# Experts' up-projections as three fp32r products in a fused attention and expert kernel

**Trace summary.** How to read it: one execution, slowest core, us unless ns; L and a number is a source line. 1 busy time by engine, 2 the same in 40 slices (tenths; PEclk the granted TensorE clock), 3 DMA queues, 4 the chain that set the end, 5 groups by cost and what they waited for, 6 DMA issues and landing times.

```text
span 1332.5 us, 22008 instructions
## 1 busy us (share of the span) xinstructions
PE 1311.6 (98%) x8720; PEld 694.7 (52%) x8720; DVE 893.8 (67%) x1024; ACT 864.7 (65%) x1052; POOL 1175.0 (88%) x537
## 2 busy tenths in 40 slices
PE   7999999999999999999999999999999999999998
PEld 5555545454545545554555555454545455454565
DVE  5767667676766676676767676766767676734654
ACT  6676766666767667676767666666767676674331
POOL 2399999999999999999999999999999999979443
PEclk9899999999999999999999999999999999999999
DMA  8010202020100102020201002020202010004231
GB/s 208 7 42 1 49 1 49 1 48 1 40 10 8 41 2 48 1 49 1 48 1 32 17 1 48 2 48 1 49 1 48 1 32 18 1 1 64 71 97 56
DMA packets 31960, 41.53 MB, mean 31 GB/s; under 512 B 4298, under 2 KB 15186, under 8 KB 31858
## 3 DMA queue, kind: packets, MB, share of 16 engines
q1 hardware_dynamic: 31714, 40.13, 12.6%
q10 hardware_dynamic: 144, 0.00, 0.0%
HBM read 13.70 MB, written 1.11 MB: 11 GB/s over the span
## 4 chain that ended last, share of the span: by engine, by line
PE 94%; DVE 3%; ACT 2%; issue 0%; DMA 0%; SPq 0%; ACTq 0%; DVEq 0%
PE ps L1254 36%; PE ps L1177 13%; PE ps L1230 9%; PE ps L1236 9%; PE ps L1233 9%; PE ps L1154 4%; PE ps L450 2%; PE ps L1280 2%; PE ps L464 2%; PE ps L1158 2%; PE ps L465 2%; PE ps L1267 2%; PE ps L1242 1%; DVE peak_parts L975 1%; DVE ps L1001 0%
## 5 line engine op out<-in xcount | busy, mean ns | idle before, releaser
L818 ACT ACTIVATE probs<-ps 128x1024 f32<-128x1024 f32 x512 | 498.6, 1032 | 78.0 <-PE ps L1236 73.4
L975 DVE TENSOR_REDUCE peak_parts<-ps 128x2 f32<-128x1024 f32 x297 | 362.1, 1223 | 243.7 <-PE ps L1177 242.0
L1254 PE MATMUL ps<-probs,v_sb 128*64 128x512 f32 x2048 | 522.8, 606 | 0.0
L903 POOL TENSOR_TENSOR acc<-acc,probs 128x1024 f32<-128x1024 f32 x192 | 458.9, 2390 | 32.9 <-ACT probs L818 31.2
L903 POOL TENSOR_TENSOR acc_odd<-acc_odd,probs 128x1024 f32<-128x1024 f32 x192 | 459.7, 2394 | 0.0
L760 ACT COPY peak_copy<-ps 128x1024 f32<-128x1024 f32 x215 | 218.6, 1017 | 247.5 <-PE ps L1177 169.5
L985 DVE TENSOR_REDUCE peak_parts<-peak_copy 128x2 f32<-128x1024 f32 x215 | 260.6, 1212 | 34.1 <-ACT peak_copy L760 34.1
L1254 PEld LDWEIGHTS ps<-probs,v_sb 128*64 128x64 f32 x2048 | 123.9, 136 | 157.4 <-issue 116.9
L1230 PE MATMUL ps<-q_hi,d_hi 64*128 64x512 f32 x512 | 202.3, 395 | 2.2 <-ACT probs L818 2.2
L1230 PE MATMUL ps<-q_hi,d_swap_hi 64*128 64x512 f32 x512 | 202.2, 395 | 0.0
L1236 PE MATMUL ps<-q_hi,d_swap_lo 64*128 64x512 f32 x512 | 201.2, 393 | 0.0
(11 more groups left out here) (161 smaller groups left out, 1495.9 us busy)
## 6 DMA issues: line engine op xcount, KB each, us to landing
k_swap_hi<-k_hi SPq DMA_DIRECT2D x64, 128.0 KB, 2.3
d_swap_hi<-d_hi SPq DMA_DIRECT2D x64, 128.0 KB, 2.3
d_swap_lo<-d_lo SPq DMA_DIRECT2D x64, 128.0 KB, 2.3
q_hi<-weights_dram SPq DMA_DIRECT2D x8, 256.0 KB, 3.3
q_lo<-weights_dram SPq DMA_DIRECT2D x8, 256.0 KB, 3.3
k_hi<-weights_dram SPq DMA_DIRECT2D x8, 256.0 KB, 3.2
k_swap_hi<-weights_dram SPq DMA_DIRECT2D x8, 256.0 KB, 3.1
probs<-in_L_ffn_w_dram SPq DMA_DIRECT2D x2, 512.0 KB, 5.3
```

The costliest lines, as they stand in the source:

```text
L818: act.activation(probs[:, kt % PROBS, :], ps[:, 2 * place:2 * place + 2, :].rearrange("p a b -> p (a b)"), ACT.Exp, scale=SCALE).then_inc( ...
L903: pool.tensor_tensor(total, total, probs[:, kt % PROBS, :], ALU.add).then_inc(added, 1)
L975: dve.tensor_reduce(peak_parts[:, :, i // STRETCHES, i % STRETCHES], ps[:, bank:bank + 2, :], AX.X, ALU.max).then_inc(peak_free, 1)
L1254: mm = pe.matmul(ps[at:at + HEAD_DIM, PV_BANK, :], v_sb[:, p, chunk_of(kt) * HEAD_DIM:(chunk_of(kt) + 1) * HEAD_DIM], probs[:, kt % PROBS, ...
```

**Starting point.**

- median of 3 runs: 1332.51 us (1332.23 to 1333.54)
- profiled execution, its own time: 1334.4 us
- its span: 1332.5 us
- TensorE busy: 1311.6 us (98%)
- VectorE, ScalarE, GpSimd busy: 893.8, 864.7, 1175.0 us
- first product up, last product down's end: 1226.4, 1329.0 us
- granted TensorE clock from 1200 to 1320 us: 1.00
- 1290 to 1300 us: busy TensorE, VectorE, ScalarE, GpSimd: 10.00, 5.37, 2.13, 4.65 us of 10
- GpSimd's product of 128x512 (`weighted`): 1.27 us
- ScalarE's table load: 1.28 us

**Task.**

```python
h = _layernorm(x) * (1 + cb) + sb
scores = sigmoid(h @ gate_w.T); _, sel = top_k(scores + expert_bias, 2)
routed = h[tok_idx] * scores_sorted[:, None]
for e in range(8):
    hid = silu(routed @ w1[e].T) * (routed @ w3[e].T)
    out_r = out_r + where(expert_ids == e, hid @ w2[e].T, 0)
shared = silu(h @ sw1.T) * (h @ sw3.T) @ sw2.T
out = shared.at[tok_idx].add(out_r * scores_sorted[:, None])
x = x + gb * out
```

**Change tried.** The weights w1 and w3 and the turned tokens are each split in a part rounded to fp32r and what that leaves. An up product becomes three fp32r products. The token weight no longer multiplies the tokens ahead of the product: VectorE multiplies the w1 half of the result by it, and the inner product is multiplied by the weight's square, which ScalarE computes and GpSimd applies (VectorE for the first two routed items). The splits are done in the last head. `inner_w` has three buffers and the down products lag by two items; the last head's sums, its output projection, and the late norm and gate move a few items later; the last group's shared expert becomes the last item.

```diff
+    {..., 27: [("turn", 0), ("turn", 1)],
+     28: [("split w1", 0), ("split w1", 1), ("split w1", 2)], 31: [("turn", 2), ("left", 0), ("left", 1)]},
+    {2: [("left", 2)], 3: [("logits", 0)], 4: [("gate", 0)],
+     17: [("split w3", 0), ("split w3", 1), ("split w3", 2)], 19: [("weights", 0), ("weights", 1), ("weights", 2)]},
...
-    + [(2, EXPERTS)] + [(1, e) for e in range(EXPERTS)] + [(3, EXPERTS)] \
-    + [(g, e) for g in (2, 3) for e in range(EXPERTS)]
+    + [(2, EXPERTS)] + [(1, e) for e in range(EXPERTS)] \
+    + [(g, e) for g in (2, 3) for e in range(EXPERTS)] + [(3, EXPERTS)]
...
-SUM_AFTER, INVERT_AFTER, SCALE_AFTER, PROJECT_AFTER, ADD_AFTER = 4, (4, 5), 6, 7, 7
-STATS_AFTER, ROOT_AFTER, RSTD_AFTER, NORM_AFTER = 8, 9, 9, 10
-GATE_AFTER = (14, 15, 16, 17)
-LATE_AFTER = {11: ("turn", 3), 13: ("logits", 1), 18: ("weights", 3)}
+SUM_AFTER, INVERT_AFTER, SCALE_AFTER, PROJECT_AFTER, ADD_AFTER = 4, (4, 5, 6, 7), 8, 10, 10
+STATS_AFTER, ROOT_AFTER, RSTD_AFTER, NORM_AFTER = 11, 12, 12, 13
+GATE_AFTER = (17, 18, 19, 20)
+LATE_AFTER = {14: ("turn", 3), 16: ("logits", 1), 22: ("weights", 3)}
+LAST_LEFT_AFTER = 15
...
 # TensorE
+def up(bank, hi, left, g, signal):
+    pe.matmul(bank, hi, h_hi[g], start=True, stop=False)
+    pe.matmul(bank, left, h_hi[g], start=False, stop=False)
+    pe.matmul(bank, hi, h_lo[g], start=False, stop=True).then_inc(signal, 1)
+pe.wait_ge(w_left, 6)
 for m in range(ITEMS):
-    pe.matmul(banks(m)[0], w1T[:, e, :], rhs, start=True, stop=True)
-    pe.matmul(banks(m)[1], w3T[:, e, :], rhs, start=True, stop=True).then_inc(ups, 1)
+    pe.wait_ge(h_left, g + 1)
...
+    up(banks(m)[0], up_weights("w1", e), w1_lo[:, e, :], g, first_ups)
+    up(banks(m)[1], up_weights("w3", e), w3_lo[:, e, :], g, ups)
...
-    if m >= 1:
-        down(m - 1)
+    if m >= 2:
+        down(m - 2)
...
 # ScalarE
 if kind == "turn":
-    act.activation(hT[:, cols], job.ps, ACT.Identity, scale=mod[:, 4:5],
+    act.activation(hT[:, cols], job.ps, ACT.Identity, scale=mod[:, 4:5], bias=mod[:, 3:4])
+    act.activation(h_hi[i], job.ps, ACT.Identity, scale=mod[:, 4:5],
                    bias=mod[:, 3:4]).then_inc(tail_free, 1)
...
+    act.activation(weight_sq[routed(m) % 2], token_weight[e], ACT.Square).then_inc(squared, 1)
...
-    act.activation(silu_sb[m % 2], banks(m)[0], ACT.Silu).then_inc(silued, 1)
+    act.activation(silu_sb[m % 2], scaled[m % 2] if m in ROUTED else banks(m)[0],
+                   ACT.Silu).then_inc(silued, 1)
+    if m + 1 in ROUTED:
+        square(m + 1)
...
+if kind in ("split w1", "split w3"):
+    act.wait_ge(peak_free, UNITS * PEAK_PAIRS)
+    for at, hi in hi_parts(name, i):
+        ins = act.copy(hi, w[:, at, :])
+    ins.then_inc(w_rounded, 1)
 # GpSimd
-weigh_tokens(pool, m, weighted_ready)
+for m in POOL_ITEMS:
+    pool.tensor_tensor(inner_w[m % 3], inner[m % 2], weight_sq[routed(m) % 2],
+                       ALU.mult).then_inc(inner_w_pool, 1)
 # VectorE
+    dve.tensor_tensor(h_lo[g], hT[:, g * BANK:(g + 1) * BANK], h_hi[g], ALU.subtract).then_inc(h_left, 1)
...
+    if m in ROUTED:
+        dve.tensor_tensor(scaled[m % 2], banks(m)[0], token_weight[e], ALU.mult).then_inc(scaled_ready, 1)
...
     dve.tensor_tensor(inner[m % 2], silu_sb[m % 2], banks(m)[1], ALU.mult).then_inc(inner_ready, 1)
-    dve.wait_ge(inner_ready, m + 1)
-    dve.tensor_tensor(inner_w[m % 2], inner[m % 2], token_weight[e], ALU.mult).then_inc(inner_w_ready, 1)
...
+    for at, hi in hi_parts(name, i):
+        ins = dve.tensor_tensor(lo[:, at, :], w[:, at, :], hi, ALU.subtract)
+    ins.then_inc(w_left, 1)
```

More of the change, by code:

```diff
@@ L63 @@
     {5: [("stats", 0)], 9: [("stats", 1)], 13: [("stats", 2)], 15: [("root", 0)], 17: [("rstd", 0)],
-     18: [("norm", 0)], 22: [("norm", 1)], 26: [("norm", 2)], 27: [("turn", 0), ("turn", 1)], 31: [("turn", 2)]},
-    {3: [("logits", 0)], 4: [("gate", 0)], 19: [("weights", 0), ("weights", 1), ("weights", 2)]},
+     18: [("norm", 0)], 22: [("norm", 1)], 26: [("norm", 2)], 27: [("turn", 0), ("turn", 1)],
+     28: [("split w1", 0), ("split w1", 1), ("split w1", 2)], 31: [("turn", 2), ("left", 0), ("left", 1)]},
+    {2: [("left", 2)], 3: [("logits", 0)], 4: [("gate", 0)],
+     17: [("split w3", 0), ("split w3", 1), ("split w3", 2)], 19: [("weights", 0), ("weights", 1), ("weights", 2)]},
 )
@@ L154, in build @@
         w3T = sb("w3T", [P, EXPERTS + 1, HID])
+        w1_lo = sb("w1_lo", [P, EXPERTS + 1, HID], F32R)
+        w3_lo = sb("w3_lo", [P, EXPERTS + 1, HID], F32R)
+        shared_hi = sb("shared_hi", [P, 2, HID], F32R)
         w2T = sb("w2T", [P, EXPERTS + 1, DIM])
@@ L378, in two, with up_weights, hi_parts @@
             return [buf[:, 0:BANK], buf[:, BANK:2 * BANK]]
-        weighted = two(acc[:, 0, :])
+        scaled = two(acc[:, 0, :])
         silu_sb = two(v_sb[:, 0, :])
-        inner = two(probs[:, 0, :])
-        inner_w = two(probs[:, 1, :])
+        inner = [peak_copy[:, i, :] for i in (0, 1)]
+        weight_sq = two(k_raw[:, 0:2 * BANK])
+        inner_w = two(probs[:, 0, :]) + two(probs[:, 1, :])[:1]
         x_out = two(probs[:, 4, :])
+        def up_weights(name, e):
+            buf, n = (k_hi, 0) if name == "w1" else (k_swap_hi, 1)
+            return buf[:, 1, e * HID:(e + 1) * HID] if e < EXPERTS else shared_hi[:, n, :]
+        def hi_parts(name, i):
+            buf, n = (k_hi, 0) if name == "w1" else (k_swap_hi, 1)
+            routed_only = slice(3 * i, min(3 * i + 3, EXPERTS))
+            parts = [(routed_only, buf[:, 1, routed_only.start * HID:routed_only.stop * HID].rearrange(
+                "p (e d) -> p e d", d=HID))]
+            return parts + [(slice(EXPERTS, ALL), shared_hi[:, n:n + 1, :])] * (3 * i + 3 > EXPERTS)
+        h_hi = [buf[:, 0, 0:BANK] for buf in (d_hi, d_lo, d_swap_hi, d_swap_lo)]
+        h_lo = [buf[:, 0, BANK:2 * BANK] for buf in (d_hi, d_lo, d_swap_hi, d_swap_lo)]
         greater = wqT[:, :].rearrange("p (b e j) -> p b e j", e=EXPERTS, j=EXPERTS)
@@ L401, in build @@
         weights_loaded = [sem(f"weights_loaded{e}") for e in range(EXPERTS)]
-        weighted_first, weighted_ready = sem("weighted_first"), sem("weighted_ready")
-        ups, silued, inner_ready, inner_w_ready = sem("ups"), sem("silued"), sem("inner_ready"), sem("inner_w_ready")
+        w_rounded, w_left, h_left = sem("w_rounded"), sem("w_left"), sem("h_left")
+        first_ups, ups, scaled_ready, silued, squared = (sem(n) for n in ("first_ups", "ups", "scaled_ready", "silued", "squared"))
+        inner_ready, inner_w_dve, inner_w_pool = sem("inner_ready"), sem("inner_w_dve"), sem("inner_w_pool")
         downs, out_ready = sem("downs"), sem("out_ready")
@@ L417, in build, with weighed @@
         LAST_OF = [max(m for m in range(ITEMS) if SEQUENCE[m][0] == g) for g in range(GROUPS)]
-        FIRST_WEIGHED = ROUTED[:3]
+        DVE_ITEMS = [m for m in range(ITEMS) if m not in ROUTED[2:]]
+        POOL_ITEMS = ROUTED[2:]
         def routed(m):
             return ROUTED.index(m)
-        SUM_AFTER, INVERT_AFTER, SCALE_AFTER, PROJECT_AFTER, ADD_AFTER = 4, (4, 5), 6, 7, 7
-        STATS_AFTER, ROOT_AFTER, RSTD_AFTER, NORM_AFTER = 8, 9, 9, 10
-        GATE_AFTER = (14, 15, 16, 17)
-        LATE_AFTER = {11: ("turn", 3), 13: ("logits", 1), 18: ("weights", 3)}
[L431 to L439, removed]
+        def weighed(eng, m):
+            if m in DVE_ITEMS:
+                eng.wait_ge(inner_w_dve, DVE_ITEMS.index(m) + 1)
+            else:
+                eng.wait_ge(inner_w_pool, POOL_ITEMS.index(m) + 1)
+        SUM_AFTER, INVERT_AFTER, SCALE_AFTER, PROJECT_AFTER, ADD_AFTER = 4, (4, 5, 6, 7), 8, 10, 10
[3 more added lines that the diff above has]
+        LAST_LEFT_AFTER = 15
         def ffn_pe(pe, tail_job, sum_last, project_last):
@@ L447, in down @@
                     pe.wait_ge(out_ready, g - 1)
-                pe.wait_ge(inner_w_ready, m + 1)
+                weighed(pe, m)
                 for k in range(4):
-                    mm = pe.matmul(ps[:, 6 + g % 2, k * P:(k + 1) * P], inner_w[m % 2][:, k * P:(k + 1) * P],
+                    mm = pe.matmul(ps[:, 6 + g % 2, k * P:(k + 1) * P], inner_w[m % 3][:, k * P:(k + 1) * P],
                                    w2T[:, e, :], start=(m == FIRST_OF[g] and k == 0),
@@ L469, in ffn_pe @@
                     project_last()
-                if m >= 1:
-                    down(m - 1)
+                if m >= 2:
+                    down(m - 2)
                 if m in LATE_AFTER:
                     tail_job(*LATE_AFTER[m])
+            down(ITEMS - 2)
             down(ITEMS - 1)
@@ L501, in ffn_act, with square @@
         def ffn_act(act):
+            def square(m):
+                g, e = SEQUENCE[m]
+                act.wait_ge(weights_loaded[e], 16 * (g + 1))
+                earlier_items = [n for n in ROUTED if n < m and routed(n) % 2 == routed(m) % 2]
+                if earlier_items:
+                    weighed(act, earlier_items[-1])
```

(87 more changed lines are left out.)

**Effect.** About level: a run takes 0.31% less time than it did.

The changed kernel takes 1329.22 us (median of 10 runs, 1322.6 to 1330.8) against 1332.27 us before (10 runs, 1330.87 to 1334.06). The ratio is 0.9969, with an interval of 0.996 to 0.9978: it is faster, by 3.1 us between the medians (the interval of the ratio stands for 2.9 to 5.3 us), where 11.5 were forecast.

The account below looks back on a forecast made before the run. The prediction took TensorE as the limit from about 1226 us on. A gain of 13 us in the stage of items less 1.5 us in the last head gave 1321 us, range 1316.5 to 1327.5 us.

Parts of the forecast that it names:

- an fp32r pass of 512 columns takes 0.22 to 0.23 us and an item 2.2 to 2.3: Stage of items, TensorE: six full-height fp32r passes take 1.30 to 1.40 us instead of 1.72, an item 2.2 to 2.3.
- this takes 11.5 to 15 us off the stage of items: Stage of items: shorter items save 11.5 to 15 us over 36 items; the net sum used 13.
- no other engine takes over in the stage: Stage of items: VectorE's two 0.69 us products, ScalarE's two operations and GpSimd's 1.27 us product per item leave TensorE the limit.
- The waits were put at 3.5 us: Stage of items: 3.5 us of waits allowed, as much as before, since ScalarE's bursts eat the banks' slack.
- The end without a wait: End of the stage: down products held back by one item fill TensorE's 2.1 us wait, worth 2 us.
- ScalarE's doubled turns and roundings cost 1.5 us: Last head: ScalarE's 1.44 us of turned blocks double and 1.6 us of rounding follows, where exponentials feed TensorE; 1.5 us charged.
- a square needing another table than SiLU: Stage of items: two 1.28 us table loads make ScalarE's item 3.8 us, kernel near 1370 us; any slower outcome given 0.05.

**Why the prediction was right about the items and wrong about the sum.**

**The main cause.** The change bought 11.3 us in the stage of items and paid most of it back in the last head. The change puts seven subtractions of two SBUF operands, four for w1 and three for the tokens, on VectorE's queue ahead of the gate, the computation of the routing weights. While GpSimd adds up the softmax sums, a subtraction lasts as long as one of its additions: 2.45 us for 128x128 elements, and 10.0 us for w1's four, which took 1.65 with GpSimd's additions cut. The gate of the first twelve blocks began 3.7 us late, its own large products then fell on GpSimd's additions as well (3.0 us each instead of 0.96), TensorE waited 5.3 us for the gate's weights and went on at half the clock. With all seven subtractions left out (the products that read their results read the rounded parts instead) the kernel took 1321.45 us instead of 1329.22, that wait was gone, and the stretch of attention that holds it took 38.2 us instead of 45.6. With GpSimd's additions cut and the subtractions kept it took 1321.14 us, though the same cut gives the old kernel 3.2 us as well, in a profile in which 1.5 us go with a higher granted clock.

**The step that an fp32r pass of 512 columns takes 0.22 to 0.23 us and an item 2.2 to 2.3.** Right, at the upper edge: passes of full height run 0.233 us apart and an item takes 2.29 us.

**The step that this takes 11.5 to 15 us off the stage of items; 13 was used.** The direction was right and the size too large. The stage fell from 102.7 to 91.4 us, 11.3. With the new order and weighting kept and the up products back in fp32 it was 100.0 us, so the products themselves are worth 8.6 and the order 2.7. Thirty-six times 0.32 us is 11.5. Of these, 1.8 went into waits, since in the new order TensorE is idle for 0.1 us with fp32 products and for 1.9 with fp32r; the last 1.1 is not accounted for.

**The step that no other engine takes over in the stage.** Right: TensorE is busy 89.5 of 91.4 us. The waits were put at 3.5 us, as many as before; TensorE was idle for 2.4 us before and for 1.9 after. The end without a wait came as said: the last three down products follow each other for 2.69 us, where before TensorE stood 2.1 us ahead of the last one.

**The step that in the last head ScalarE's doubled turns and roundings cost 1.5 us, and nothing else does.** This is the step that failed. It looked at ScalarE, which feeds the exponentials, and put VectorE's subtractions at nothing without a reason, though VectorE's idle time of 12.7 us before the gate might have been given as one. It counted 1.44 us of doubled turns and 1.6 of rounding; there are three turned groups and two sets of weights, 5.5 us of ScalarE's time in all, but they cost only 0.8 us: 36.6 against 35.8 us of stretch between the new and the old kernel with GpSimd's additions cut. The subtractions cost 7.4 us of that stretch and 7.8 us between the medians. The rows to read it from were in the trace before: on VectorE's timeline the gate's product L537 took 0.96 us and L539, of the same shape, 3.03, the one begun while GpSimd was idle and the other with it at work, and the gate ended only 3.6 us ahead of the transposes that use it. At the durations without GpSimd, 1.65 us for w1's four and 0.69 for each of the tokens', seven subtractions are 3.7 us and would have fitted. At one GpSimd addition of 2.4 us each they are 17 us, an estimate; they can begin 8 us before the gate's exponential is done (1184.5 to 1192.5 us), so the gate would be 9 us late, 5.4 more than it had to spare. Measured were a start 3.7 us late, a gate 5.2 us longer, and a wait of 5.3. That the estimate comes so near is luck, as it has the start too late and leaves out the gate's own lengthening.

The Trainium skill, in "SBUF — State Buffer", section "SBUF: two separate sides", says that a VectorE operation with two SBUF inputs and a GpSimd operation that reads SBUF exclude each other for a whole instruction, whichever starts first. The traces agree: 2.45 us for a subtraction that takes 0.29 with GpSimd's additions cut, and additions of GpSimd that go from 2.38 to as much as 3.1 us.

**The rival that a square needing another table than SiLU ends near 1370 us.** It did not come true. ScalarE's table loads are as many as before (ten), and the squares took 0.63 us each between the SiLUs.

**The range, 1316.5 to 1327.5 us.** The median lies 1.7 us above it. The kernels without the loss, 1321.1 us with GpSimd's additions cut and 1321.5 with the seven subtractions left out, lie where the forecast of 1321 put the change. That agreement is in part luck: the gain of the stage was sized 1.7 us too large and ScalarE's cost 0.7 too large, which cancel in part, and the first of the two kernels holds a cut that helps the old one too.

**What stays open.** With w1's four subtractions left out and the tokens' three kept the kernel took 1324.7 us (1321.4 to 1327.7), between the two outcomes, and its slowest run, the profiled one, still had a wait of 5.7 us though its gate began on time; w1's split alone put into the old kernel cost only 1.9 us. So the loss is not a sum of subtractions. It also depends on how long the gate itself takes, and the gate, 6.7 us with GpSimd's additions cut, took 12.1 to 20.3 us beside them: 12.1 where GpSimd was idle for 3.3 us early in it, 19.8 where it was idle for 0.3. That this idle time sets the length fits these profiles and was not tested by itself. In three profiles of the changed kernel, as it is, with its up products back in fp32 and without w1's subtractions, TensorE's wait was 5.3, 8.1 and 5.7 us. A kernel that keeps all subtractions and does them after the gate was not tried.

**What to carry to other kernels.**

An idle engine is not free engine time if its operations have to take turns with those of another, as VectorE's of two SBUF operands did with GpSimd's additions: price an operation at the duration that its like has in this trace beside the same neighbour. Before putting work ahead of something that is waited for, read how long before its use that thing is done, here 3.6 us. And where work is moved to an engine that seems to have room, look at what is next on its queue, not at its busy share.

**What the runs showed of the hardware.**

When both had operations of two SBUF operands waiting, VectorE and GpSimd took turns: w1's four subtractions, of 128x128 to 128x384, took 10.0 us while GpSimd did four additions. Reductions did not suffer, the gate's reduction over 768 elements took 0.95 us beside GpSimd and without it; products that read PSUM took their usual 0.69 us. A tensor_scalar of 96 elements, which has one tensor operand, took between 0.20 and 2.37 us; what decides that was not looked into.

The granted clock from 40 to 50 us of the span, in the prologue, differed between runs, and everything behind it was shifted. These are the windows 40 to 50 us of four kernels, the one before, the one before with GpSimd's additions cut, the one after, and the one with the up products back in fp32; the columns are as above, with the clock third from the end:

```profile
40.00:50.00 10.00, 8.41 (x41) 5.04 (x39) 7.53 (x9) 3.19 (x8) 0.00 (x0) 0.72 0.01 2
```
```profile
40.00:50.00 10.00, 8.39 (x50) 5.38 (x50) 8.13 (x10) 3.37 (x8) 0.00 (x0) 0.83 0.01 2
```
```profile
40.00:50.00 10.00, 8.15 (x65) 5.28 (x64) 8.19 (x10) 4.91 (x10) 1.92 (x1) 1.00 0.01 2
```
```profile
40.00:50.00 10.00, 8.15 (x64) 5.29 (x64) 8.25 (x10) 4.83 (x9) 1.86 (x1) 1.00 0.01 2
```

The transposes of token group 2 began at 1187.62, 1186.28, 1184.17 and 1183.87 us in them. All eight profiles fall in line: 1187.6 to 1187.9 at a clock of 0.72 to 0.74, 1186.3 at 0.83, 1183.9 to 1184.5 at 1.00, old kernels and new ones among them, though only new ones had 1.00. The clock is not the whole of it: of the 3.45 us between the first and the third, 1.2 were there before the clocks parted (TensorE's transposes of the gate's weight matrix began at 43.66 and 42.42 us). Why the clock differs was not tried, and whether it also moves the medians is open. So the spans of two single profiles, 7.8 us apart here, are no measure of this change; the stretches inside them are, together with the medians.
